# Two shared-expert units of the first expert stage issued during the first router's index arithmetic

## What was changed

Two of the four shared units (groups 0 and 1) are taken out of f0 and run within g0. In f0 the first hidden banks and the two remaining shared groups are shifted to fit. In g0 the hidden products of the early units go through ScalarE twice (Silu of one, copy of the other), are multiplied in SBUF by GpSimd, and are kept in `wb`, the buffer of the second experts' weights. The load of those weights (`f1`) therefore waits until both early results have been read. f0's wait of TensorE for `slot_ready` moves from the stage's start to its third pair of products.

```diff
-SHARED = 4
+NEARLY = 2
+SHARED = NG - NEARLY
...
-            inverse_dve(eng, link, st)
+            inverse_dve(eng, link, st, lambda eng: early_result_dve(eng, 0))
...
+        def early_up_pe(eng, c):
+            u, f = divmod(c, FB)
+            pair = 5 - 2 * (c % 2)
+            if c == 0:
+                eng.wait_ge(sem["x_ready"], total("a0", "x_ready"))
+            if c == 1:
+                eng.wait_ge(sem["lg_ready"], total("r0", "lg_ready"))
+            if c >= 2:
+                eng.wait_ge(sem["early_act"], ec("early_act", c - 1))
+            eng.matmul(ps[:, pair, :], W1[:, E - 1, f * P:(f + 1) * P], group_columns(u), start=True, stop=True)\
+               .then_inc(sem["early_h1"], 1)
+            eng.matmul(ps[:, pair + 1, :], W3[:, E - 1, f * P:(f + 1) * P], group_columns(u), start=True, stop=True)\
+               .then_inc(sem["early_h"], 1)
+
+        def early_down_pe(eng, u):
+            eng.wait_ge(sem["early_mid"], ec("early_mid", FB * (u + 1)))
+            for j in range(GT):
+                for f in range(FB):
+                    last = eng.matmul(ps[:, EY_BANK[u], j * P:(j + 1) * P], EMID[:, u, f, j * P:(j + 1) * P],
+                                      W2[:, E - 1, f, :], start=(f == 0), stop=(f == FB - 1))
+            last.then_inc(sem["early_y"], 1)
+
+        def early_result_dve(eng, u):
+            x = group(xs, u)
+            eng.wait_ge(sem["early_y"], ec("early_y", u + 1))
+            eng.tensor_tensor(x, x, quad(ps[:, EY_BANK[u], :]), ALU.add).then_inc(sem["early_read"], 1)
+
+        def early_act(eng):
+            eng.wait_ge(s_zero, 16 * 2)
+            warm(eng, ACT.Silu)
+            for c in range(FB * NEARLY):
+                u, f = divmod(c, FB)
+                pair = 5 - 2 * (c % 2)
+                if c == 2:
+                    exp_gate(eng, "g0")
+                    warm(eng, ACT.Silu, 26)
+                eng.wait_ge(sem["early_h1"], ec("early_h1", c + 1))
+                eng.activation(EMID[:, u, f, :], ps[:, pair, :], ACT.Silu)
+                eng.wait_ge(sem["early_h"], ec("early_h", c + 1))
+                if c >= 2:
+                    eng.wait_ge(sem["early_mid"], ec("early_mid", c - 1))
+                eng.activation(ESIDE[:, c % 2, :], ps[:, pair + 1, :], ACT.Copy).then_inc(sem["early_act"], 1)
+
+        def early_pool(eng):
+            for c in range(FB * NEARLY):
+                u, f = divmod(c, FB)
+                eng.wait_ge(sem["early_act"], ec("early_act", c + 1))
+                eng.tensor_tensor(EMID[:, u, f, :], EMID[:, u, f, :], ESIDE[:, c % 2, :], ALU.mult)\
+                   .then_inc(sem["early_mid"], 1)
+
+        def g0_pe(eng):
+            wait_loads(eng, "f0")
+            early_up_pe(eng, 0)
+            early_up_pe(eng, 1)
+            cum_pe(eng, "g0", 1, A3)
+            for c in range(2, 6):
+                early_up_pe(eng, c)
+            early_down_pe(eng, 0)
+            early_up_pe(eng, 6)
+            early_up_pe(eng, 7)
+            inverse_pe(eng, "g0")
+            early_down_pe(eng, 1)
...
             def hidden_bank(c):
-                return 2 * (c % deep) if gated else c % deep
+                return 2 * ((c + 2) % deep) if gated else c % deep
...
+                        if gated and c == 2:
+                            eng.wait_ge(sem["slot_ready"], total("g0", "slot_ready"))
...
                 if gated:
                     product(0)
+                    early_result_dve(eng, 1)
...
+            rows_out_sp(eng, 0)
+            eng.wait_ge(sem["early_read"], total("g0", "early_read"))
             load("f1")
-            rows_out_sp(eng, 0)
...
-                if st in ("f0", "f1", "f3"):
+                if st in ("f1", "f3"):
                     eng.wait_ge(sem["slot_ready"], total("g" + st[1], "slot_ready"))
```

More of the change, by code:

```diff
@@ L143 @@
     ("r0", 1, dict(**_ROUTER, normal_ready=NG, dve=12)),
-    ("g0", 1, dict(exp_in=1, exp_ready=1, cum_in=1, cum_ps=1, hot_ready=4, inv_ps=1, slot_ready=1, dve=36)),
+    ("g0", 1, dict(exp_in=1, exp_ready=1, cum_in=1, cum_ps=1, hot_ready=4, inv_ps=1, slot_ready=1, dve=36,
+                   early_h1=FB * NEARLY, early_h=FB * NEARLY, early_act=FB * NEARLY, early_mid=FB * NEARLY,
+                   early_y=NEARLY, early_read=NEARLY)),
     ("f0", 1, _units("f0")),
@@ L379, in turn_side_act, with warm @@
                .then_inc(sem["cols_ready"], 1)
-        def warm(eng, function):
-            eng.activation(slack[:, 27:28], const("neghalf"), function)
+        def warm(eng, function, at=27):
+            eng.activation(slack[:, at:at + 1], const("neghalf"), function)
         def turn_act(eng, stage, i, k, dst, bank=0):
@@ L1279, in build, with group_columns, ec @@
         ROWS_OF = {"f0": CAP0, "f1": CAP1}
+        def group_columns(g):
+            return XALL[:, g * GW:(g + 1) * GW]
+        EMID = wb[:, 0:NEARLY * FB * GW].rearrange("p (u f c) -> p u f c", u=NEARLY, f=FB)
+        ESIDE = wb[:, NEARLY * FB * GW:(NEARLY * FB + 2) * GW].rearrange("p (n c) -> p n c", n=2)
+        EY_BANK = (7, 6)
+        def ec(name, k):
+            return count("g0", name, 0, k)
+        def early_up_pe(eng, c):
[11 more added lines that the diff above has]
+               .then_inc(sem["early_h"], 1)
@@ L1295, in columns @@
             def columns(u):
-                return XALL[:, u * GW:(u + 1) * GW] if u < shared else XTS[:, (u - shared) % 2, 0:width(u)]
+                return group_columns(u + NEARLY) if u < shared else XTS[:, (u - shared) % 2, 0:width(u)]
             def hidden_bank(c):
-                return 2 * (c % deep) if gated else c % deep
+                return 2 * ((c + 2) % deep) if gated else c % deep
             def pool(eng):
@@ L1327, in turn @@
                     eng.wait_ge(sem["xt_ready"], count(st, "xt_ready", 0, r))
+                    if gated and r == 0:
+                        eng.wait_ge(sem["early_read"], total("g0", "early_read"))
                     for n in range(3):
@@ L1350, in down @@
                     eng.wait_ge(sem["y_read"], count(st, "y_read", 0, u))
+                    if gated and u == 0:
+                        eng.wait_ge(sem["early_read"], ec("early_read", 1))
                     eng.wait_ge(sem["mid_ready"], count(st, "mid_ready", 0, FB * (u + 1)))
@@ L1419, in result @@
                     if u < shared:
-                        x = xs[:, GT * u:GT * u + GT, :]
+                        x = group(xs, u + NEARLY)
                         eng.tensor_tensor(x, x, quad(ps[:, 7, :]), ALU.add).then_inc(sem["y_read"], 1)
@@ L2514, in _ @@
                         turns[st](eng, i)
-                elif st in ("g0", "g3"):
+                elif st == "g0":
+                    g0_pe(eng)
+                elif st == "g3":
                     cum_pe(eng, st, 1, A3)
@@ L2552, in _ @@
                         turns[st](eng, i)
-                elif st in ("g0", "g3"):
+                elif st == "g0":
+                    early_act(eng)
+                elif st == "g3":
                     exp_gate(eng, st)
@@ L2577, in _ @@
                     router_pool(eng, st)
+                if st == "g0":
+                    early_pool(eng)
                 if st in ("a1", "a2"):
```

## The computation

```python
h = layernorm(x) * g + b                       # 2048 x 128
logits = h @ Wr                                # 7 routed experts
gates, picks = softmax over the top 2          # two experts for each token
routed = for each expert e: its first CAPACITY rows of h through
         (silu(rows @ W1[e]) * (rows @ W3[e])) @ W2[e], weighted by the gate
shared = (silu(h @ W1s) * (h @ W3s)) @ W2s     # all tokens, hidden width 512
x = x + shared + routed
```

## The kernel as it stood

| what | value |
|---|---|
| device time, median of 3 | 1195.41 us |
| profiled execution: its time, its span | 1195.72 us, 1193.8 us |
| busy in the span: PE, DVE, ACT, POOL | 68%, 57%, 33%, 31% |
| stage g0, logits copied to slots written | 151.7 to 178.1 us |
| stage f0, first product to last | 178.2 to about 281 us |
| ACT copy of 128x512 from PSUM (L378) | 597 ns each |
| load of 2 MB of the second experts' weights | 9.4 us, two of them |

### One profiled run, no edit

The page is one execution under the profiler, slowest core; times in us unless marked ns, Lnnn a source line. Parts: engine busy times, 40 slices in busy tenths (PEclk is TensorE's granted clock), DMA queues, the critical chain, the costliest instruction groups (busy, mean ns, idle before and its releaser), DMA issues.

```text
span 1193.8 us, 16494 instructions
## 1 busy us (share of the span) xinstructions
PE 815.7 (68%) x5317; PEld 587.0 (49%) x5318; DVE 679.3 (57%) x2109; ACT 394.8 (33%) x791; POOL 374.3 (31%) x407
## 2 busy tenths in 40 slices
PE   4899529994573643755823449999889886439782
PEld 2677525663452432644622336665444443428772
DVE  3675473334776775781038854555597877453223
ACT  2453402221211121002311322223687785316551
POOL 3000103163111124005741200081894400127883
PEclk9899559998575575556975559999699999559997
DMA  8800520012300002001144000000000000101114
GB/s 249 262 3 2 142 53 20 8 43 76 89 1 1 0 1 61 1 1 31 45 151 99 0 1 1 1 1 9 4 7 9 9 1 1 35 16 43 45 45 118
DMA packets 80534, 50.22 MB, mean 42 GB/s; under 512 B 24308, under 2 KB 72428, under 8 KB 80458
## 3 DMA queue, kind: packets, MB, share of 16 engines
q1 hardware_dynamic: 75018, 39.15, 12.1%
q0 software_dynamic: 5440, 10.13, 3.3%
HBM read 35.79 MB, written 13.50 MB: 41 GB/s over the span
## 4 chain that ended last, share of the span: by engine, by line
PE 27%; issue 10%; DVE 8%; ACT 7%; POOL 4%; DMA 2%; DVEq 0%; SPq 0%; POOLq 0%
ACT work L2186 5%; PE ps L2121 4%; PE ps L1179 3%; PE ps L1155 3%; PE ps L1157 3%; PE ps L1469 2%; PE ps L2095 2%; PE ps L1491 2%; PE ps L2108 1%; DMA work<-xtok,slots 1%; PE ps L746 1%; ACT cs L2190 1%; PE ps L1341 1%; POOL work L1548 1%; POOL ytok L1559 1%
## 5 line engine op out<-in xcount | busy, mean ns | idle before, releaser
L1306 POOL DMA_INDIRECT work<-xtok,slots x45 | 45.8, 1018 | 141.0 <-issue 76.2
L2186 ACT ACTIVATE work<-ps 128x1024 f32<-128x1024 f32 (+1 forms) x96 | 82.6, 881 | 8.3 <-PE ps L2095 7.0
L367 POOL TENSOR_TENSOR work<-work,con 128x4 f32<-128x4 f32 x24 | 25.4, 1056 | 181.5 <-DVE work L356 181.5
L373 PE MATMUL ps<-con,work 128*128 128x128 f32 x64 | 16.8, 414 | 86.2 <-DVE work L361 76.3
L1936 DVE TENSOR_SCALAR work<-work 128x1024 f32<-128x1024 f32 (+1 forms) x64 | 52.6, 829 | 21.0 <-ACT work L2186 19.7
L2095 PE MATMUL ps<-ax 49*128 49x512 bf16 (+3 forms) x256 | 51.9, 316 | 15.7 <-ACT work L2186 14.5
L779 POOL TENSOR_TENSOR work<-work,con 128x4 f32<-128x4 f32 x16 | 16.5, 1032 | 146.9 <-DVE work L800 89.1
L378 ACT ACTIVATE work<-ps 128x512 f32<-128x512 f32 x16 | 9.6, 597 | 152.0 <-PE ps L373 152.0
L1313 POOL DMA_INDIRECT ytok<-work,slots x45 | 44.9, 997 | 47.2 <-DVE work L1427 29.0
L1548 POOL DMA_INDIRECT work<-xtok,slots x40 | 41.8, 1044 | 50.2 <-DVE slots L941 38.4
L1469 PE MATMUL ps<-work 128*128 128x128 f32 x320 | 48.0, 297 | 12.2 <-issue 9.7
(11 more groups left out here) (392 smaller groups left out, 2230.4 us busy)
## 6 DMA issues: line engine op xcount, KB each, us to landing
wb<-in_L_ffn_W SPq DMA_DIRECT2D x2, 2048.0 KB, 9.4
wb<-in_L_ffn_W SPq DMA_DIRECT2D x16, 256.0 KB, 6.2
hT<-ytok SPq DMA_DIRECT2D x16, 256.0 KB, 4.6
wa<-in_L_ffn_W SPq DMA_DIRECT2D x2, 1792.0 KB, 14.3
xtok<-hT SPq DMA_DIRECT2D x3, 1024.0 KB, 5.1
ytok<-wb SPq DMA_DIRECT2D x1, 2560.0 KB, 17.4
work<-ytok SPq DMA_DIRECT2D x8, 256.0 KB, 5.0
wa<-in_L_ffn_W SPq DMA_DIRECT2D x7, 256.0 KB, 5.6
```

Of the source, the lines that this page charges most:

```text
L1306: eng.indirect_dma_start(XE[:, r % XE_DEEP, n, :], None, xtok, row_index(0, 3 * r + n), bounds_check=B * S, oob_is_err=False)\
L2186: eng.activation(hat_places(kind, T, e), gap_banks(kind, e), ACT.Abs).then_inc(sem["gap_read"], 1)
```

## Forecast, written ahead of the run

VectorE's small operations were taken to bound g0 and TensorE f0's shared units. The sum was 1195.4 - 20.9 + 1.4 = 1175.9 us, predicted as 1176 us, range 1170 to 1184.

## Timing with the edit

The edit saved 1.2% of the run time.

The changed kernel takes 1181.28 us (median of four, 1178.51 to 1183.84) against 1196.01 us before (median of four, 1193.07 to 1198.77). The ratio is 0.9877, 95% interval [0.9839, 0.9915]: about 14.7 us faster, where 20 us had been forecast.

A forecast was written before the change was run, and what follows sets the result against it.

The forecast's parts named there:

- VectorE sets the pace in the index arithmetic, TensorE in the shared units: VectorE's small operations pace g0 for 26.5 us, logits to f0's first product; TensorE paces f0's shared units.
- Two units fewer take away 20.9 us: In f0, each shared unit occupies TensorE for 10.4 us, so two fewer save 20.9 us, all on the path.
- The clock rises after some 3.3 us of dense products: TensorE's clock rises after about 3.3 us of dense work, a loss of nearly 2 us now paid in g0.
- GpSimd needs 1.27 us for each tile, under TensorE's 1.7, and so the slots come 0 to 2 us later: In g0, ScalarE's 1.2 us and GpSimd's 1.27 us per product pair stay under TensorE's 1.7; slots 0 to 2 us later.
- case for no gain: g0 clock held at 0.50, products 15 us late, GpSimd traffic stretching VectorE 6 us; about 1196 us; 0.05 within 0.5%.
- The last down product delays the expert stage by 2 us, which a warm start repays: Between g0's inversion and f0, the last down product (3.6 us) delays f0 about 2 us, repaid by its warm start.
- Gathers and the later weight load do each other no harm: Gathers have over 10 us of slack before their transposes, enough for the later weight load beside them.
- +1.4 us: Net cost added back in the forecast's sum against the 20.9 us taken from f0's shared units.

## Afterwards

### Why the gain was 14.7 us and not 20

The main cause of the gain is that two of the four shared units, 10.4 us of TensorE each, left the stage in which TensorE sets the pace and went into one in which it was idle. In the trace the stretch from the expert stage's first product to its first routed product fell from 40.78 to 18.38 us, by 22.4 us. The index arithmetic ahead of it (VectorE turns the logits into the list of slots; TensorE does two running sums and, near the end, 32 thin products, the inversion) gave back 9.3 us of that, so 13.1 us are left from the logits copy to the first routed product. Of the 9.3 us, 5.4 us are later slots, because VectorE waits for GpSimd's multiplies, and 4.0 us are the last down product of the moved units, which stands between the inversion and the expert stage.

Point by point:

- *VectorE sets the pace in the index arithmetic, TensorE in the shared units.* Right. The early up products were done 21 us after the logits copy, before the one-hot tiles that the inversion reads were, and never held it up.
- *Two units fewer take away 20.9 us.* Right in size: 22.4 us, of which about 1.5 us is the start at full clock, which had been forecast too.
- *The clock rises after some 3.3 us of dense products.* Right in kind: the granted clock was 0.50 for the first 4.1 us of the early products and 1.00 from 154.5 us on. As a result the running-sum products came out faster, and the 0.95 us of the first stretched copy were won back there.
- *GpSimd needs 1.27 us for each tile, under TensorE's 1.7, and so the slots come 0 to 2 us later.* This is the step that failed. GpSimd's pace was priced, but not what its instructions do to VectorE: seven operations of VectorE were stretched by 6.3 us in all, and the last slot write came 5.4 us later. With the multiplies cut to 4 columns, all else in place, every one of the seven went back to its old duration, the slots came 6.0 us sooner, and the kernel took 1173.37 us. The prediction had this effect, at 6 us, only in its case for no gain. The other part of that case, a clock held at 0.50 and products 15 us late, did not come.
- *The last down product delays the expert stage by 2 us, which a warm start repays.* Half right. The stage did start at full clock, and with the down product at full clock, too, the delay would by an estimate have been 4.0 - 2.3 = 1.7 us. But the down product ran at the low clock for most of its time, 5.99 us instead of 3.65, because TensorE had been idle for 4.9 us ahead of a thin inversion, and the delay was 4.0 us. With filler products in that idle time the down product took 3.65 us. With it issued ahead of the inversion the expert stage began 5.8 us sooner and the kernel took 1175.62 us.
- *Gathers and the later weight load do each other no harm.* Right as far as the trace shows: the load was issued from 194.5 us on, together with the ninth gather, and met the next gathers from 204.6 us on. The transposes of the first routed unit followed the down products at once, and the stretch from the first routed product to the first transfer of the next stage took 71.5 us before and after.

The term that was mis-sized is the +1.4 us set against the 20.9: it came to 9.3 - 1.5 = 7.8 us. With it the sum gives 1182.3 us; the forecast was 1176 us, and 1181.28 us were measured. That this lies in the range of 1170 to 1184 us is due to the width of the range, and not to the terms behind it.

The Trainium skill's page "SBUF — State Buffer", section "Who interferes with whom", states the rule at work: VectorE and GpSimd share one pair of SBUF ports, and it is an exclusive lock, under which the one that comes second is blocked and not slowed down. The trace agrees. Copies, scalar operations and products with both inputs in SBUF waited up to 1.07 us, about one multiply; an operation with a PSUM input (0.42 us) did not wait; and a 4-column multiply grew from 0.20 to 1.17 us beside a long VectorE operation.

What isn't tied to the change: the logits copy came 1.6 us earlier, after untouched attention code. In the four edited kernels, with that same code, it came between 150.18 and 152.38 us after the start (151.71 us before the change, 150.13 us after), so this is a difference between executions. Of the 14.65 us that the profiled execution was ahead at its first routed product, 12.2 us were left at its end. From the first routed product to the end, again in untouched code, the changed and the four edited kernels took 974.0 to 977.2 us, and the kernel before took 974.8 us. The medians' gain of 14.7 us (10 to 19 us by its interval) agrees with the 13.1 us located in the trace; nothing shows that the 1.6 us between them has a cause of its own. The runs of the changed kernel spread by 5 us. Those with 4-column multiplies (1173.2 to 1173.5 us) and with the down product ahead (1174.0 to 1178.3 us) lie below all of them (1178.5 to 1183.8 us); those with quartered multiplies and with fillers don't, and rest on their traces.

### What to carry to other kernels

When work is moved beside a chain of small VectorE operations, count each wide GpSimd instruction as a possible wait of nearly its own length for the next copy, scalar operation or two-input SBUF operation that it overlaps, and not as free because GpSimd was idle. Here eight multiplies of 1.3 us made seven waits of 0.5 to 1.07 us. Cutting the wide instruction shortens the single wait but makes more of them. And when TensorE's work is packed into idle time, put the last piece where it ends the idle time and not behind it: a piece behind a pause may be paid at full length and at the low clock.

### What was unexpected about the hardware

- A VectorE operation of 128x16 took 1.12 us instead of 0.18 us beside a GpSimd multiply, and a 128x4 GpSimd multiply 1.17 us instead of 0.20 us beside a VectorE operation of 1.16 us: the wait depends on the other engine's instruction, not on one's own size.
- Cutting GpSimd's multiplies into four lowered VectorE's waits only from 6.3 to 3.8 us in all, as the quarters took 1.84 us a tile instead of 1.3 and met operations that had been left alone.
- Ten filler instructions of 128x512 in TensorE's idle time, with small ones in the inversion, made the product behind them take 3.65 us instead of 5.99: added work shortened the path.
